# Adding the weighted expert outputs to x by accumulating DMAs instead of by GpSimd, for the first five batches

**Trace summary.** The page is one execution under the profiler, slowest core; times in us unless marked ns, Lnnn a source line. Parts: engine busy times, 40 slices in busy tenths (PEclk is TensorE's granted clock), DMA queues, the critical chain, the costliest instruction groups (busy, mean ns, idle before and its releaser), DMA issues.

```text
span 528.3 us, 7922 instructions
## 1 busy us (share of the span) xinstructions
PE 423.8 (80%) x2465; PEld 330.0 (62%) x2465; DVE 412.7 (78%) x745; ACT 412.6 (78%) x788; POOL 410.9 (78%) x445
## 2 busy tenths in 40 slices
PE   1736474666679988997899889978998998998986
PEld 1423142234457866786678666957797686887875
DVE  2068979999988899989987998899889858855320
ACT  4499765676599969994999699859987978875663
POOL 3355985799589969997999799978998887777243
PEclk9958657688799999998999999999999999999999
DMA  7561276056306540655047504660453064050000
GB/s 215 216 267 55 56 186 238 2 137 192 149 3 160 161 159 5 159 160 179 2 108 213 179 3 93 181 228 2 98 143 102 2 122 139 20 81 2 20 11 10
DMA packets 20409, 58.87 MB, mean 111 GB/s; under 512 B 2032, under 2 KB 13344, under 8 KB 14736
## 3 DMA queue, kind: packets, MB, share of 16 engines
q1 hardware_dynamic: 16240, 41.60, 22.3%
q0 software_dynamic: 4128, 16.78, 16.0%
HBM read 39.24 MB, written 2.36 MB: 79 GB/s over the span
## 4 chain that ended last, share of the span: by engine, by line
PE 34%; ACT 22%; DVE 16%; POOL 13%; issue 11%; DMA 2%; SPq 1%; POOLq 0%; DVEq 0%; ACTq 0%
PE pO L448 9%; PE pH L438 9%; POOL hC L934 7%; ACT dA L507 6%; PE pG L388 4%; DVE hC L713 4%; PE pG L409 3%; PE pG L417 3%; DVE hs L811 3%; ACT hm L553 2%; ACT xn L514 2%; DVE hC L718 2%; ACT L507 2%; DVE ysum L725 2%; PE pG L368 2%
## 5 line engine op out<-in xcount | busy, mean ns | idle before, releaser
L934 POOL TENSOR_TENSOR hC<-hs,hC 128x512 f32<-128x512 f32 (+1 forms) x144 | 178.7, 1280 | 27.2 <-DVE hs L811 27.1
L811 DVE TENSOR_TENSOR_SCAN hs<-dA,pBC 128x512 f32<-128x512 f32 (+1 forms) x128 | 146.2, 1142 | 0.2
L448 PEld LDWEIGHTS pO<-m2w,hm 128*128 128x128 f32 x1024 | 122.4, 192 | 12.4 <-issue 10.9
L448 PE MATMUL pO<-m2w,hm 128*128 128x128 f32 x1024 | 127.1, 276 | 2.0 <-ACT ym L527 1.6
L438 PE MATMUL pH<-x3T,m1wp 128*128 128x512 f32 (+1 forms) x432 | 112.9, 397 | 10.1 <-ACT hm L553 10.1
L914 POOL TENSOR_TENSOR xs<-xs,ym 128x512 f32<-128x512 f32 (+1 forms) x72 | 88.9, 1234 | 32.2 <-ACT ym L527 25.0
L706 DVE TENSOR_TENSOR pBC<-u,pBC 128x512 f32<-128x512 f32 (+1 forms) x144 | 90.2, 626 | 30.2 <-PE pBC L420 29.8
L553 ACT ACTIVATE hm<-pH 128x512 f32<-128x512 f32 (+1 forms) x144 | 72.6, 548 | 37.6 <-PE pH L438 36.3
L420 PE MATMUL pBC<-bc,sel 96*128 96x512 bf16 (+1 forms) x144 | 56.7, 396 | 45.4 <-DVE hs L811 45.4
L438 PEld LDWEIGHTS pH<-x3T,m1wp 128*128 128x128 f32 x432 | 74.4, 192 | 29.8 <-ACT hm L553 12.7
L507 ACT ACTIVATE dA<-delta,negA 128x512 f32<-128x512 f32 (+1 forms) x144 | 84.3, 667 | 0.2
(11 more groups left out here) (104 smaller groups left out, 651.6 us busy)
## 6 DMA issues: line engine op xcount, KB each, us to landing
hC<-crows SPq DMA_DIRECT2D x28, 1024.0 KB, 4.6
hC<-hC POOLq DMA_DIRECT2D x14, 1024.0 KB, 6.9
hC<-crows SPq DMA_DIRECT2D x8, 512.0 KB, 3.8
hC<-hC POOLq DMA_DIRECT2D x4, 512.0 KB, 5.1
out<-xs SPq DMA_DIRECT2D x7, 256.0 KB, 5.3
hid<-in_moe_w SPq DMA_DIRECT2D x1, 1024.0 KB, 6.1
m2w<-in_moe_w SPq DMA_DIRECT2D x1, 1024.0 KB, 8.1
ym<-in_conv_rows SPq DMA_DIRECT2D x1, 512.0 KB
```

Source lines behind the costliest of these rows:

```text
L448: last = nc.tensor.matmul(tok(pO, j), hm[:, (e % 2) * FE + f, j * P:(j + 1) * P], m2w[:, e, f, :], start=(f == 0), stop=(f == FE - 1))
L811: nc.vector.tensor_tensor_scan(hs[:, n % R_H, 0:length(scan)], dA[:, n, 0:length(scan)], wide(B_bank(scan, n), scan), carry[:, n:n + 1] if ...
L934: nc.gpsimd.tensor_tensor(hC[:, n, 0:length(scan)], hs[:, n % R_H, 0:length(scan)], hC[:, n, 0:length(scan)], ALU.mult).then_inc(hC_done, 1)
```

**Old kernel.**

| what | value |
|---|---|
| time, median of three | 531.28 us |
| profiled execution: its time, its span | 530.23 us, 528.3 us |
| TensorE matmul, busy | 423.8 us (80%) |
| VectorE, busy | 412.7 us (78%) |
| ScalarE, busy | 412.6 us (78%) |
| POOL (GpSimd), busy | 410.9 us (78%) |
| hC products on POOL (L934), 144 of them | 178.7 us, 1280 ns each |
| additions of ym to xs on POOL (L914), 72 of them | 88.9 us, 1234 ns each |
| chain that ended last | PE 34%, ACT 22%, DVE 16%, POOL 13%, issue 11% |

**Computes.**

```python
x = x + attn_ref(layernorm(x), ...)          # Mamba (state scan over 16 states) and feed-forward
flat = layernorm(x)
cw = zeros((T, E)).at[arange(T)[:, None], topk_idx].add(topk_w)   # two of eight weights are not zero
h = silu(einsum('td,edf->etf', flat, w1))
y = einsum('etf,efd->etd', h, w2)
x = x + einsum('etd,te->td', y, cw)          # the sum the change is about
```

**Patch.** The first 40 additions (five batches of eight experts) are issued as DMAs of POOL's queue from ym to xs that accumulate; their landing counts up a semaphore of its own. The 32 others stay on POOL. Whoever waited for the k-th addition (POOL before the next one, ScalarE and VectorE before ym is written again, the queue that stores the output) now waits for the landing of the k-th DMA, or for the (k-40)th addition on POOL.

```diff
+BY_DMA = 5 * NE
...
+        acc_landed = sem("acc_landed")
...
+        def wait_added(engine, k):
+
+            if k <= BY_DMA:
+                engine.wait_ge(acc_landed, 16 * k)
+            else:
+                engine.wait_ge(acc_done, k - BY_DMA)
...
-                    sp.wait_ge(acc_done, b * NE + NE)
+                    wait_added(sp, b * NE + NE)
...
-                    act.wait_ge(acc_done, b * NE + e - 1)
+                    wait_added(act, b * NE + e - 1)
...
-                    dve.wait_ge(acc_done, b * NE + e - 1)
+                    wait_added(dve, b * NE + e - 1)
...
             def add_expert(b, e):
                 pool.wait_ge(ym_done, b * NE + e + 1)
                 if b * NE + e >= 1:
-                    pool.wait_ge(acc_done, b * NE + e)
-                nc.gpsimd.tensor_tensor(xu(b), xu(b), ym[:, e % 2, 0:length(b)], ALU.add).then_inc(acc_done, 1)
+                    wait_added(pool, b * NE + e)
+                if b * NE + e < BY_DMA:
+                    nc.gpsimd.dma_start(xu(b), ym[:, e % 2, 0:length(b)], accum_op=ALU.add).then_inc(acc_landed, 16)
+                else:
+                    nc.gpsimd.tensor_tensor(xu(b), xu(b), ym[:, e % 2, 0:length(b)], ALU.add).then_inc(acc_done, 1)
```

**Forecast.** The prediction took the chain over TensorE, ScalarE and VectorE as the bound, with POOL slack; 4.4 us saved a batch pays for 1 to 3 us of stalls, so 531.28 us less 0.3 at most: 531.0 us, range 526.5 to 537.

**Effect.** The edit cost 1.7% of the run time.

The changed kernel takes 541.77 us (median of four runs, 538.24 to 545.97), beside 531.45 us before (530.23 to 534.53). The ratio is 1.0171, with a 95% interval of 1.0125 to 1.0218: about 9 us slower by the ratio, 10.3 us by the medians.

A forecast was written before the change was run, and what follows sets the result against it.

The forecast's parts named there:

- POOL's time is off the path: From about 150 to 410 us the chain runs over TensorE, ScalarE and VectorE; a cheaper POOL moves its idle time, not the end.
- The landing: Accumulating DMAs of 1024 and 512 KB land after 6.9 and 5.1 us; one of 256 KB should take about 4.2 us.
- stalls of 0 to 1 us: POOL's wait for the previous addition's landing at each of four short gaps (3.7 to 5 us) a batch; 1 to 3 us a batch.
- The slack: POOL stands 11.7 us in four rounds, 2.9 us a round, before gating ysum until VectorE has finished it; counted against stalls.
- the 4.4 us saved a batch: POOL's time saved by issuing DMAs (0.68 us) for additions (1.23 us): about 0.55 us each, nearly all off the path.
- ScalarE's wait of 0.2 us behind the shift: Between 150 and 370 us the only wait of another engine behind POOL; removing it gains 0.3 us at most.
- VectorE was nearly not reached by the stalls: VectorE is four states ahead of POOL at most, and a stall of 0 to 1 us does not reach it.
- The case for slower: Additions landing after 7 us: four waits of about 2.6 us, 3.2 us left in each of five batches, 547 us; slower 0.32.

**Why the prediction was wrong: typical landings, and slack in the wrong place.**

**Main cause.** The changed kernel is 1.7% slower (ratio 1.0171; 541.77 beside 531.45 us) because POOL, in its program order, stands until the previous addition has landed. That made its layer norm at the end of a round late; ScalarE waits for the last step of this norm, the shift, and TensorE for ScalarE, at the start of the next round. With all 40 DMAs kept at their size, but every second one sent to another target, so that each waits only for the one before the last, the kernel took 530.13 us (ratio 0.9936), though the DMAs landed even later. That run took away the wait; the issues, the traffic and the slower POOL instructions beside them stayed. The shift at the end of a round is not the only way from the wait to the loss: with one addition of eight back on POOL, ScalarE's wait behind POOL's shifts fell from 14.3 to 3.7 us, POOL waited for landings at another place, ahead of an earlier norm, and the kernel took 542.72 us.

**POOL's time is off the path: right.** The forecast held that a cheaper POOL would gain nearly nothing. With the first 40 additions cut to 16 of 512 columns, without DMAs, the kernel took 529.21 us (ratio 0.9951): half a per cent for some 8 us of POOL's time a batch.

**The landing: the middle right, the tail missed.** The forecast worked out 4.2 us from two larger transfers of the same queue; 4.1 us is the median measured. But its sum put that one number beside each gap and so found stalls of 0 to 1 us, 1 to 3 us a batch; landings went from 3.3 to 8.2 us, and single stalls reached 3.8 us, 16.1 us over four rounds, 4.0 us a round. The long ones share the DMA engines with 1024 KB transfers: the loads of C and the sums of quarters of hC by DMA. With both of these cut to an eighth, all landings lay between 3.3 and 4.5 us, the stalls of the same four rounds fell to 1.2 us, and the kernel took 534.64 us beside 533.7 us (ratio 1.0019, 0.9986 to 1.0052). Cutting only one of the two left 538.3 and 540.01 us. The Trainium skill, DMA: Bandwidth & Descriptors, in the section on queues, rings and completion order, says that each DMA engine goes round between the queue rows that have work, a packet at a time. An addition that took 8.0 us to land beside a C load of another queue, while the hC sums were cut, fits that; no run shows the order of the packets.

**The slack: the step that failed.** The forecast set POOL's idle time before it multiplies the finished scan output (ysum), 2.9 us a round, and the 4.4 us saved a batch against the stalls, and took ScalarE's wait of 0.2 us behind the shift as a sign that nobody needs POOL. With the stalls as measured, 4.0 us a round, this sum would still have found no loss. Its credit stands in the wrong place. Of the 16.1 us of stalls 13.9 fall in slots 10 to 14 of a round's 16, and the shift follows in slot 15, ahead of the idle time: that slack cannot pay for it. And a short wait is no slack: in the four rounds before the change the shift ended at most 0.6 us ahead of its use (0.4 us in the rows, 292.23 and 292.64 us), and once ScalarE waited for it. After the change ScalarE waited 14.3 us behind it in four rounds. VectorE was nearly not reached by the stalls, as the forecast said (0.5 us behind a landing); the path went past it.

**The clock takes a part.** Behind a pause of TensorE the granted clock was 0.50, 1.2 in place of 2.4 GHz, from 300 to 304 us, and 16 matmuls took 3.62 us where the same 16 took 1.95 us ahead of the pause. From 150 to 425 us the clock fell so in three rounds after the change, in two of them for longer than before, and in two rounds before it. The forecast had no term for this. How much of the loss it is was not measured apart: the round with a wait of 3.80 us and a full clock lost nothing against the kernel before, whose clock had fallen there.

**A slower norm, which by itself costs nothing.** Being late, POOL's norm falls together with VectorE's sums of hC: rstd (a power of 128x4 elements) took 1.89 us where it took 1.03 us before, and the shift 0.54 in place of 0.20 us. The Trainium skill, GPSIMD Engine Reference, in its key points, says that GpSimd shares its SBUF interfaces with VectorE, with contention where a VectorE instruction has two SBUF inputs. The VectorE instruction in those rows reads two parts of hC, and the rows agree. With each DMA waiting only for the one before the last, rstd took 1.96 us in three of four rounds too, and the kernel lost nothing (530.13 us). What it adds where the norm is already late was not measured apart.

**The case for slower had the right cause of the stalls.** The forecast's other case named landings of 7 us beside C loads and hC sums, and 547 us. It too took the slack before ysum and the saved time off the stalls, so its sum was not the right one; not all short gaps were hit in each round, and the measured time lies between its two cases.

**What to carry to other kernels.**

When an engine's own work becomes a DMA and the engine must wait in order for its landing, price that wait by the longest landing beside the transfers that run there, not by the typical one; the median of 4.1 us hid 8.2 us. Count slack only ahead of the consumer that needs it: idle time later in the round pays for nothing, and a wait of nearly zero can be a path with 0.6 us to spare. Where a second target is at hand, alternate between the two and wait for the transfer before the last: as many DMAs of the same size then cost nothing here (530.13 us).

**What was not expected of the hardware.**

A transfer of 256 KB took from 3.3 to 9.1 us to land; with the large transfers of both kinds cut, 3.3 to 4.5 us. Putting the one addition beside the second hC sum back on POOL regained nothing (542.72 us), as the wait moved to the addition issued 0.8 us behind an output store, which landed after 8.0 us; ScalarE's wait behind POOL's shifts fell from 14.3 to 3.7 us and the loss stayed. A POOL operation on 128x4 elements took 1.89 instead of 1.03 us beside two VectorE additions, of 128x1024 and 128x512.
